# Half a batch's neighbour search with each row tile of the first layer, and a gather loop that searches two and a half batches ahead

### What does this kernel compute?

```python
def _L0_xattn_ref(x1, x2, ...):                      # first step
    return jnp.matmul(fake_quant(x1, ...), fake_quant(x2, ...))

def _L1_xattn_ref(xyz, feat, W, b, gamma, beta):     # fourth step
    idx = bknn(xyz[:, 0:2, :], K)                    # top_k of -distance, K = 32
    g = jnp.take_along_axis(feat, idx_flat[:, None, :], axis=2)
    x = jnp.einsum('bnkf,gf->bnkg', g, W) + b
    mean, var = jnp.mean(x, axis=(0, 2), ...), jnp.var(x, axis=(0, 2), ...)
    x = relu(gamma * (x - mean) * rsqrt(var + eps) + beta)
    return jnp.max(x, axis=-1)

x = x + _L0_xattn_ref(_layernorm(x), ctx, ...)
x = x + _L0_attn_ref(_layernorm(x), ...)
x = x + _L0_ffn_ref(_layernorm(x), ...)
x = x + _L1_xattn_ref(ctx, _layernorm(x), ...)
x = x + _L1_attn_ref(_layernorm(x), ...)
x = x + _L1_ffn_ref(_layernorm(x), ...)
```

### What does the change do?

LAG becomes 2, so LAST becomes 14. Each row tile of the first layer goes with half of a batch's search: tiles 0 and 1 with batch 0, tiles 2 and 3 with batch 1. Batch 2 is searched in the gaps of the stages between, and during the gather of batch g VectorE searches the second half of batch g + 2 and then the first half of batch g + 3. The loads, key copies, distances and turns of indices follow this order; the query weights and the next distances stand ahead of a tile's fourth context product; the first maxima are moved to DRAM and back ahead of the load of the last batch's indices. The diff, cut to its core:

```diff
@@ -31,7 +31,7 @@
 Q = D // KNN
-LAG = 4
+LAG = 2
 EXC = round(D * 0.8)
...
@@ -87,7 +87,8 @@
 LEFT = 4
-HOT_BEFORE = {0: 0, 3: 1, 6: 2, 8: 3}
+SEARCHED = (0, 3, 6, 8, STEPS)
+REST = (LEFT, LEFT + 2, LEFT + 4, LEFT + 6, STEPS)
 MAX_AFTER = 2
...
@@ -396,15 +397,16 @@
             def next_tile(t):
-                load_pts(t + 1)
                 for j in range(JB):
...
-            with sp.Fori(0, NT - 2) as t:
-                next_tile(t)
-                store_idx(t)
-            next_tile(NT - 2)
+            load_pts(1)
+            next_tile(0)
+            next_tile(1)
+            load_pts(2)
+            store_idx(0)
+            next_tile(2)
...
@@ -434,22 +435,24 @@
-            def middle(b, i, last, first=False):
+            def stage(g, slot):
+                hold(sp, g_mm, g * NG * MT + 2 * MT)
+                load_idx(g + 1, (slot + 1) % 2)
+            def points_and_indices(b, last):
                 if not last:
-                    load_pts(b + (i + 1))
-                hold(sp, g_mm, (b + (i - LAG)) * NG * MT + 2 * MT)
-                load_idx(b + (i - LAG + 1), (i + 1) % 2)
-                if not first:
-                    store_idx(b + (i - 1))
-            middle(LAG, 0, False, True)
-            middle(LAG, 1, False)
-            with sp.Fori(LAG // 2 + 1, B // 2 - 1) as pair:
-                b = pair * 2
-                for i in range(2):
-                    middle(b, i, False)
-            middle(B - 2, 0, False)
-            middle(B - 2, 1, True)
+                    load_pts(b + 2)
+                store_idx(b)
+            with sp.Fori(0, LAST // 2 - 1) as pair:
+                for slot in range(2):
+                    stage(pair * 2 + slot, slot)
+                    points_and_indices(pair * 2 + (slot + LAG), False)
+            for slot in range(2):
+                stage(LAST - 2 + slot, slot)
+                points_and_indices(B - 2 + slot, True)
...
@@ -461,16 +464,11 @@
-            for b in range(B - LAG + 1, B):
-                sp.wait_ge(g_mm, (b - 1) * NG * MT + 2 * MT)
-                load_idx(b, b % 2)
-                if b == LAST + 1:
-                    store_idx(B - 1)
-                if b == B - JB + 1:
-                    store_max(0, B - JB)
-                    for t in range(NT - 1):
-                        load_max(t)
+            store_max(0, B - JB)
+            for t in range(NT - 1):
+                load_max(t)
+            sp.wait_ge(g_mm, (B - 2) * NG * MT + 2 * MT)
+            load_idx(B - 1, (B - 1) % 2)
             store_max(B - JB, B)
...
@@ -671,10 +669,9 @@
-            with dve.Fori(0, NT) as t:
-                for half in range(2):
-                    for k in range(STEPS):
-                        search_step(t, half, k)
+            for t in range(NT):
+                for k in range(STEPS):
+                    search_step(t // 2, t % 2, k)
                 dve.wait_ge(ctx_mm, t * JB + (JB + 2))
...
@@ -867,14 +866,14 @@
-            def two_batches(g, last, first_ones=False, turns=False):
+            def two_batches(g, last, first_ones=False, turns=False, ends_here=False):
...
                     for i in range(NG):
-                        half, first = i // (NG // 2), i % (NG // 2)
+                        half, first = 1 - i // (NG // 2), i % (NG // 2)
                         codes(g + slot, slot, i, last)
...
@@ -886,23 +885,23 @@
                                 as_sums(0, LAST, False)
-                            if last and not turns and slot:
+                            if last and slot:
                                 as_sums(LAST, B - 1, True)
...
                             continue
-                        if first_ones and not slot:
-                            if LEFT + i < STEPS:
-                                first_search(1, LEFT + i, LEFT + i + 1)
+                        if half == 0 and slot and ends_here:
                             continue
-                        at = sorted(HOT_BEFORE)
-                        for k in range(at[first], (at + [STEPS])[first + 1]):
-                            search_step(g + (slot + LAG), half, k)
+                        if first_ones and not slot and half:
+                            first_search(1, REST[first], REST[first + 1])
+                            continue
+                        for k in range(SEARCHED[first], SEARCHED[first + 1]):
+                            search_step(g + (slot + LAG + (1 - half)), half, k)
             two_batches(0, False, True)
-            with dve.Fori(1, LAST // 2) as pair:
+            with dve.Fori(1, LAST // 2 - 1) as pair:
                 two_batches(pair * 2, False)
+            two_batches(LAST - 2, False, ends_here=True)
             two_batches(LAST, True, turns=True)
-            two_batches(LAST + 2, True)
             gather_stats(B - 1, 1, True)
...
@@ -1024,23 +1023,21 @@
                 act.activation(q1T[:, :, :].rearrange("p c n -> p (c n)"), psM[:, 0:D // 2].bitcast(BF16), ACT.Copy).then_inc(q1t_sb, 1)
-                for half in range(2):
-                    for j in ((1, 2, 3), (4,))[half]:
-                        for stage, k in ((scale_ctx, j + 2), (round_ctx, j + 1), (centre_ctx, j)):
-                            if k < JB:
-                                stage(t, k)
-                            elif not last:
-                                stage(t + 1, k - JB)
-                    if last and half:
-                        attention_weights()
-                    float_idx(t, half)
-                    next_keys(t, half)
-                    copy_idx(t, half)
-            with act.Fori(0, NT - 1) as t:
-                first_layer(t, False)
-            first_layer(NT - 1, True)
+                for j in (1, 2, 3, 4):
+                    for stage, k in ((scale_ctx, j + 2), (round_ctx, j + 1), (centre_ctx, j)):
+                        if k < JB:
+                            stage(t, k)
+                        elif not last:
+                            stage(t + 1, k - JB)
+                    if j == 3:
+                        if last:
+                            attention_weights()
+                        float_idx(t // 2, t % 2)
+                        next_keys(t // 2, t % 2)
+                copy_idx(t // 2, t % 2)
+            for t in range(NT):
+                first_layer(t, t == NT - 1)
...
@@ -1149,7 +1146,7 @@
-            def two_batches(g, last, halves, first_ones=False, turns=False):
+            def two_batches(g, last, bring_keys, first_ones=False, turns=False):
...
@@ -1161,23 +1158,19 @@
                             sums(g + (slot - 1), NG - 1, last and not (turns and slot == 0))
-                        if i % (NG // 2) == 0 and halves[2 * slot + i // (NG // 2)]:
-                            late = i == 0
-                            bring(g + (slot + LAG - late), int(late), halves[2 * slot + i // (NG // 2)] == 2)
-                        if i % (NG // 2) == NG // 2 - 1 and halves[2 * slot + i // (NG // 2)]:
-                            late = i < NG // 2
-                            copy_idx(g + (slot + LAG - late), int(late))
+                        if not last and i % (NG // 2) == 0:
+                            bring(g + (slot + LAG), i // (NG // 2), bring_keys[slot])
+                        if not last and i % (NG // 2) == NG // 2 - 1:
+                            copy_idx(g + (slot + LAG), i // (NG // 2))
...
             pairs = LAST // 2
-            two_batches(0, False, (0, 2, 2, 2), True)
+            two_batches(0, False, (True, True), True)
             with act.Fori(1, pairs - 1) as pair:
-                two_batches(pair * 2, False, (2, 2, 2, 2))
-            two_batches((pairs - 1) * 2, False, (2, 2, 2, 1))
-            two_batches(pairs * 2, True, (1, 0, 0, 0), turns=True)
-            with act.Fori(pairs + 1, B // 2) as pair:
-                two_batches(pair * 2, True, (0, 0, 0, 0))
+                two_batches(pair * 2, False, (True, True))
+            two_batches((pairs - 1) * 2, False, (True, False))
+            two_batches(pairs * 2, True, (False, False), turns=True)
             sums(B - 1, NG - 1, True)
...
@@ -1270,35 +1263,34 @@
                 turned = psM[:, 0:D // 2].bitcast(BF16)
-                columns = q1[:, bass.ds(t, 1), :].rearrange("p a (k c) -> p (a c) k", c=KC)
+                columns = q1[:, t:t + 1, :].rearrange("p a (k c) -> p (a c) k", c=KC)
                 for c in range(KC):
...
                 pe.wait_ge(q1t_sb, t + 1)
-                for half in range(2):
-                    for j in ((0, 1, 2), (3,))[half]:
-                        pe.wait_ge(ctx_up, t * JB + (j + 1))
-                        if j == 0:
-                            pe.wait_ge(fin1, t * 2 + 1)
-                        if last and j in (1, 2):
-                            (value_weight if j == 1 else value_bias)()
-                        rows = slice(S * j, S * j + S)
-                        for c in range(KC):
```

(76 more changed lines are left out.)

### What does the profiler show before the change?

One profiled execution on the slowest core, in us unless ns is written; L12 is line 12 of the kernel. 1 busy time (PEld: TensorE's weight loads), 2 busy tenths in 40 slices (PEclk: granted clock), 3 DMA queues, 4 the chain that ended last, 5 costly groups with the idle time before them and its releaser, 6 DMA issues.

```text
span 808.3 us, 19928 instructions
## 1 busy us (share of the span) xinstructions
PE 620.7 (77%) x7375; PEld 268.1 (33%) x7375; DVE 740.1 (92%) x1724; ACT 665.5 (82%) x774; POOL 455.5 (56%) x266
## 2 busy tenths in 40 slices
PE   1566868776778877788877888788778759999598
PEld 0221223453543332233333333233233324444243
DVE  6979999999884699999999999999999999999852
ACT  3898995433478999999899999999999977999711
POOL 3000006120329999999999999999999960000000
PEclk9985578786858999998999999999999999999879
DMA  6344453000413225050432505043150533650001
GB/s 222 122 156 154 148 172 124 2 2 2 209 58 163 114 104 211 7 216 26 195 132 86 215 5 216 30 190 158 60 215 3 216 131 141 238 215 2 27 1 52
DMA packets 20060, 95.80 MB, mean 119 GB/s; under 512 B 7573, under 2 KB 12705, under 8 KB 15882
## 3 DMA queue, kind: packets, MB, share of 16 engines
q1 hardware_dynamic: 19978, 94.59, 30.2%
HBM read 90.13 MB, written 2.88 MB: 115 GB/s over the span
## 4 chain that ended last, share of the span: by engine, by line
DVE 35%; PE 21%; ACT 18%; issue 13%; POOL 8%; DMA 2%; SPq 1%; DVEq 1%; ACTq 0%; POOLq 0%
PE psG L1434 11%; DVE idx L670 10%; ACT hot L1092 9%; POOL hot L565 8%; DVE val L665 8%; DVE left L667 6%; ACT junk L1142 5%; PE psG L1478 4%; DVE xnT L848 3%; PE psK L1206 2%; DVE gst L845 1%; DMA pts_dram<-hot 1%; SPq L348 1%; DVE st L615 1%; ACT spread L973 1%
## 5 line engine op out<-in xcount | busy, mean ns | idle before, releaser
L1434 PE MATMUL psG<-hot,fcur 128*32 128x512 bf16 x6144 | 380.4, 397 | 91.9 <-ACT hot L1092 57.3
L565 POOL TENSOR_SCALAR hot<-spread,stepb 128x2048 uint8<-128x2048 f16 x216 | 421.9, 1986 | 15.2 <-DMA fcur<-feat 15.2
L1092 ACT ACTIVATE hot<-spread,stepb 128x2048 uint8<-128x2048 f16 x200 | 388.4, 1994 | 1.1 <-POOL hot L556 1.1
L1434 PEld LDWEIGHTS psG<-hot,fcur 128*32 128x32 bf16 x6144 | 157.8, 100 | 314.9 <-ACT hot L1092 77.8
L670 DVE FIND_INDEX8 idx<-val,key 128x8 uint32<-128x512 f32 x256 | 170.5, 685 | 0.0
L665 DVE MAX8 val<-left 128x8 f32<-128x512 f32 x192 | 122.6, 680 | 0.0
L848 DVE TENSOR_REDUCE xnT<-psG 128x512 f32 (+1 forms) x128 | 86.7, 677 | 21.2 <-ACT junk L1142 21.1
L667 DVE MATCH_REPLACE8 left<-val,left 128x512 f32<-128x512 f32 x128 | 85.5, 675 | 0.0
L1206 PE MATMUL psK<-pts 4*128 4x512 f32 x128 | 71.3, 680 | 18.0 <-DMA pts<-pts_dram 17.9
L835 DVE TENSOR_SCALAR hot<-spread,pos 128x2048 bf16<-128x2048 f16 x96 | 66.2, 746 | 0.1
L526 POOL COPY spread<-wkv 128x512 f32<-128x512 f32 x1 | 0.6, 610 | 113.2 <-DMA hot<-in_L_attn_Wo 113.2
(11 more groups left out here) (256 smaller groups left out, 559.5 us busy)
## 6 DMA issues: line engine op xcount, KB each, us to landing
spread<-idx_dram SPq DMA_DIRECT2D x16, 4096.0 KB, 11.7
spread<-in_ctx SPq DMA_DIRECT2D x16, 1024.0 KB, 4.8
fcur<-feat SPq DMA_DIRECT2D x16, 96.0 KB, 13.0
x<-in_x SPq DMA_DIRECT2D x1, 1024.0 KB, 5.3
hot<-in_L_attn_Wo SPq DMA_DIRECT2D x1, 1024.0 KB
hot<-in_L_attn_mask SPq DMA_DIRECT2D x1, 1024.0 KB, 6.6
hot<-in_L_attn_weight SPq DMA_DIRECT2D x1, 1024.0 KB, 8.8
key<-max_dram SPq DMA_DIRECT2D x16, 64.0 KB, 2.0
```

Of the source, the lines that this page charges most:

```text
L565: pool.tensor_scalar(low_bytes(i % 2, m), spread[:, slot, RG * D * i:RG * D * (i + 1)], SAT, stepb[:, m:m + 1], ALU.mult, ALU.add).then_in ...
L1092: act.activation(low_bytes(i % 2, m), spread[:, slot, RG * D * i:RG * D * (i + 1)], ACT.Identity, bias=stepb[:, m:m + 1], scale=SAT).then_ ...
L1434: mm = pe.matmul(psG[F * j:F * j + F, i % 4, :], fcur[:, slot, part, m, :], hot[:, i % 2, m, D * j:D * j + D], start=(part == 0 and m == O ...
```

### How long did it take before?

| what | before |
| --- | --- |
| time, median of 3 runs | 810.86 us (809.19 to 812.43) |
| the profiled execution, its own time | 810.01 us |
| its span in the profile | 808.3 us |
| mean granted TensorE clock | 0.894 |
| VectorE busy | 740.1 us (92%) |
| ScalarE busy | 665.5 us (82%) |
| TensorE busy | 620.7 us (77%) |
| GpSimd busy | 455.5 us (56%) |

### What did the forecast say?

It took GpSimd to bound the first twelve gather batches, and VectorE's code blocks to follow in the last four. Its terms were 810.9 + 26 - 7 - 4 + 3 = 828.9, say 828 us, range 817 to 837.

### Did it help?

Slower: a run takes 1.9% more time than it did.

| what | before | after |
| --- | --- | --- |
| time, median (lowest to highest) | 810.64 us (809.19 to 812.43) | 826.57 us (823.07 to 829.41) |
| ratio to before, 95% interval | | 1.019 (1.0163 to 1.0217) |
| the profiled execution, its own time | 810.01 us | 828.76 us |
| its span in the profile | 808.3 us | 827.0 us |
| mean granted TensorE clock | 0.894 | 0.884 |

The kernel became slower by 15.9 us in the medians, 18.7 us between the two traces. (Two executions further down were slow ones with a low mean granted clock, one of the kernel before at 928.67 us and 0.62 and one with the product first at 843.07 us and 0.71, and the ratios and ranges leave them out.) From the page of the changed kernel: the slices of VectorE and GpSimd, the shares of the chain of waits that ended last, and two groups of instructions.

What follows compares the result with a forecast made beforehand.

Steps and rivals of the forecast that it cites:

- The pace of a slow batch is GpSimd's, 35.2 us.: Gather loop, first twelve batches: GpSimd, making 18 code blocks each and hardly idle, sets the pace at 35.2 us a batch.
- Two batches moved cost 26 us.: Gather loop: two batches go from the fast kind (22.2 us) to the slow kind (35.2 us), adding 26 us.
- The first layer gives back 7 us at its last row tile, not the 58 us of search taken out.: First layer: ScalarE has hardly a gap, so the last context product ends near 143 us; 7 us back, not 58.
- All of the 7 us are carried to the end.: From the first layer to the kernel's end: the sum subtracts the whole 7 us, with no loss on the way.
- The handover is 4 us shorter, as VectorE has half a search less there.: Gather loop, fourteenth batch: VectorE has half a search less, making the handover to the fast batches some 4 us shorter.
- The last batch's late load costs 3 us.: End of the gather loop: last batch's indices are requested after the maxima are moved, which may cost 3 us.

Runs made afterwards that it cites:

- the product first: The changed kernel with TensorE making the last row tile's query weights and next distances after the fourth context product instead of ahead of it; 825.9 us, ratio 1.017.

### Why was the prediction right, and the term of it that was off?

The change moved two of the sixteen batches of the gather loop from the fast kind to the slow kind, and that is the main cause of the 15.9 us: a batch whose codes GpSimd helps to make takes 35.6 us, one whose codes VectorE and ScalarE make takes 22.5 us, and the two cost 24.8 us between the traces.

- **The pace of a slow batch is GpSimd's, 35.2 us.** Right. GpSimd makes 18 blocks a batch, 1.95 us apart and without a pause from its first to its last: 35.2 us. Two tests bear it out. The old kernel with only the code makers of two batches exchanged, and no search in those two, took 828.8 against 810.5 us; VectorE was busy 4 of 20 us in them and GpSimd 20 of 20. The changed kernel with half of the loop's search left out took 827.0 us (826.6 us with the whole of it), with a batch at 35.2 us. With the whole search VectorE is full as well, and its sums come every 35.6 us; it falls 0.4 us a batch behind GpSimd and catches up in the last slow batch. The chain of waits named VectorE first, and was no evidence: two engines were full, and only removing work from one shows which one matters. No run took blocks from GpSimd, so what a lighter GpSimd would bring is not shown; ScalarE, busy 19.2 of 20 us, is near.
- **Two batches moved cost 26 us.** Measured 24.8 us between the traces: 69.8 us for two more slow intervals, less two of 22.5 us. What is missing is nearly all one interval of the trace before, which was 36.8 us instead of 35.6 us.
- **The first layer gives back 7 us at its last row tile, not the 58 us of search taken out.** Right at the place that was named. Four half batches fewer of search left VectorE waiting 54.8 us for the context product. The final update of x started at 144.88 instead of 151.91 us. The row tiles became 2.1 us shorter each (26.0 for 28.2 us), where 1.6 us of key and index copies and a single wait were forecast. VectorE did hold that last update before, as it was searching when the product came (144.80 us) and took it up at 150.15 us. But with half of the first layer's search left out of the old kernel, and nothing else, its row tiles stayed at 28.2 us, the update came 3.5 us earlier, ScalarE was not ready for it, and the time was 809.6 against 810.5 us. So less search alone brings nothing. How the 7 us divide between what ScalarE no longer does, the new order and the search was not tried.
- **All of the 7 us are carried to the end.** This term was off in the trace of the result: the lead was 7.0 us at the update of x, 6.1 us ahead of the experts' products, 4.7 us at GpSimd's first block and 3.3 us at the first sums of the loop. It was luck that the total hardly shows it. In three more traces, of kernels with the same code up to the loop (one has a lighter search from there on), the lead was 10.3 to 11.1 us at the update and 7.7 to 8.8 us at the first sums. So 2 to 4 us were lost on the way every time, for which the sum had no term, and the lead itself varied by 4 us. One piece of that is a product of TensorE, which took 6.29 or 3.70 us by the granted clock; the rest was not traced.
- **The handover is 4 us shorter, as VectorE has half a search less there.** The mechanism is right, the size was low: 6.3 us. The sums of the last slow batch came 14.2 us after GpSimd's last block before and 7.8 us after it in the changed kernel.
- **The last batch's late load costs 3 us.** Right: VectorE waited 3.3 us for the features, which were requested 11 us after their indices were stored. (The 13 us from issue to landing that were quoted for the indices are those of the features; the indices' own row on the page before has 11.7 us.) With the load put ahead of the move of the maxima the interval fell from 26.4 to 23.0 us, and the loop from 496.7 to 493.9 us.

The errors of size went both ways and cancelled: 24.8 for 26, -3.3 for -7, -6.3 for -4, +3.4 for +3. The measured terms sum to 18.6 us over the trace before, where 18 was forecast. The medians show 15.9 us, and 19.5 us when the same kernel was run again (829.1 against 809.6 us), so a forecast to within 1 us is closer than the kernel repeats itself.

### What carries over to other kernels?

When work is shifted between two stages, price each stage by the engine that holds it, not by the work that moves: here 56 us fewer of search in the first layer were worth nothing by themselves, as ScalarE stayed busy 26.5 of the 28.2 us of a row tile, while two batches more with GpSimd among the makers cost 25 us, although no engine got a longer instruction. Where two engines are both full in the profile, halve the work of one in an experiment before believing the chain. The starts of the blocks point the same way: here the engine that never paused set the total, and the one that was full beside it caught up in the last slow batch. And look at what a queue now does ahead of an urgent load: a store and twelve small loads ahead of it made one batch 3.4 us longer here.

### What did the hardware show that was not expected?

GpSimd's code block took 1.97 us whether VectorE was searching without a gap or idle for nearly 80% of the time, so the two did not disturb each other here. And the changed kernel spread over 7 us between executions (823.1 to 830.5), where eleven executions of the kernel before beside them lay between 808.7 and 812.4 us (in the other set of runs they lay between 807.0 and 816.9 us, so how much of the spread belongs to the change stays open); one product of eight instructions took 3.70, 5.40 or 6.29 us in three traces, by the clock that was granted.
